# Head products of the first time block, split over the two halves of TensorE's columns

## The chip, the cores and the metric

The kernel runs on one core of one Trainium2 chip. The metric is the device time of one execution in microseconds (us). A core has five engines with a queue each: TensorE (PE in the profile; PEld is its weight load), VectorE (DVE), ScalarE (ACT), GpSimd (POOL) and SyncE (SP, which only issues transfers here). They share SBUF; TensorE writes its results to PSUM, eight banks of 128 partitions x 512 float32.

## What is computed

The reference is one block of a sequence model, on 8 batch elements of 256 tokens with 128 features: an attention-like layer built from long convolutions, a layer norm, a feed-forward part with ternary weights (128 to 512 to 512 to 512 to 128, SiLU gate and two GELUs), and a second layer norm. The part that the change touches is the second convolution:

```
kv = kq * vv                    # per head: outer product over 16 head dims, 8 x 8
y = irfft(rfft(kv, n) * rfft(ssm_kernel, n))[..., :l]     # along the tokens, one filter per h
y = y + kv * D[:, None]
y = (q5 * y).sum(axis=1)
```

The kernel does this causal convolution in the time domain: for each of the H = 16 filters a Toeplitz matrix (with D on its diagonal) is multiplied with kv.

## The kernel before

**Tiling.** The 256 tokens are two time blocks of P = 128, the 8 batch elements two halves of 4 (`CT`), which gives four chunks c = 0 to 3. Chunks 0 and 1 are the first time block of the two batch halves, chunks 2 and 3 the second. Per chunk there are 8 pairs of filters (p). A head step `head c p` (lines 798 to 813) makes one bank of PSUM: for each of the two filters h of the pair it multiplies the 128x128 Toeplitz block `t[:, 0:P]` (the stationary operand, 128 input tokens by 128 output tokens) with the 256 columns of kv that belong to h (4 batch elements x 64). The operands are full float32. For chunks 2 and 3 a first product with the far block `t[:, P:]` and the kv of the first time block is accumulated into the same bank (line 811), and line 812 adds the near one; for chunks 0 and 1 line 812 stands alone. In the trace of one float32 product there are two LDWEIGHTS and two MATMULs.

**Around a head step.** GpSimd makes kv per pair (line 426). For chunks 0 and 1 all of it is kept (`kv0a`, `kv0b`), for chunks 2 and 3 it goes to four rotating buffers, so that a later kv step waits for the head step four places before it (`full(pool, ("head", ...))`, line 423). VectorE multiplies the bank with q (`qy`, line 616) and sums (`ys`, line 625). After eight pairs of a chunk come two transposes and the output projection on TensorE (`ytr` line 820, `wo` line 828), the residual and the layer norm on VectorE, GpSimd and ScalarE, another transpose (`x1tr`, line 841), and the feed-forward products (`up`, `hid`, `down`: line 852; the last ones lines 870 to 890). In front of the head steps TensorE does the projections (`qkv`, lines 775 and 777) and the spectral transforms (`fwd` line 784, `inv` line 797) of the first convolution, whose products are formed on VectorE (line 606) and GpSimd (lines 401 and 414).

**Order.** Each engine runs its steps in an order written out by hand (`PE_ORDER`, `DVE_ORDER`, `ACT_ORDER`, `POOL_ORDER`); nothing is reordered when it runs. In `PE_ORDER` each step names its PSUM bank, and `into` (line 711) waits until the former content of the bank is read. The head steps of chunks 0 and 1 stand there in these unbroken stretches: 0 0 and 0 1; 0 2 to 0 6; 0 7; 1 0; 1 1 to 1 4; 1 5 and 1 6; 1 7. Between them are `fwd`, `inv`, `qkv`, `ytr`, `wo` and one small product, `wtest` (line 834), which has one column of weights. Signals are counted on one semaphore a kind: `made["head"]` is raised by the last matmul of a head step (line 813).

Of the kernel before, what the change touches and what calls it, by code (L numbers as in the profile page):

```python
# [13 lines left out]
P = 128  # L14
# [4 lines left out]
HALF = 2  # L19
# [102 lines left out]
def build(nc, a):  # L122
# [23 lines left out]
    with ExitStack() as ctx:  # L146
# [142 lines left out]
        def upto(kind, c):  # L289

            return max(n for s, n in nth.items() if s[:2] == (kind, c))

        def qkv_of(c):
            return max(nth["qkve", c * CT + i] for i in range(CT))
# [14 lines left out]
        def tiles(c):  # L309
            return tok[:, c, 0, :].rearrange("p (b e) -> p b e", b=CT)  # L310
# [4 lines left out]
        def kv_of(c, p):  # L315
            return kv0[c][:, p, :] if c < HALF else kv1[:, ((c - HALF) * PAIRS + p) % KVR, :]
# [393 lines left out]
        def _(pe):  # L710
# [44 lines left out]
            def attention(s):  # L755
                if s[0] == "spec":
                    pe.wait_ge(kk_ready, 1)
                    out = into(s)

                    for part in (0, 1):  # L760
# [4 lines left out]
                        ins = nc.tensor.matmul(far, dft[:, f], kkT[:, P:], start=False, stop=True)  # L765
                    ins.then_inc(made["spec"], 1)
                elif s[0] == "qkv":
                    t = s[1]
                    if nth[s] == 1:
                        pe.wait_ge(loaded["wqkv"], 16)  # L770
                    piece = next(i for i, (lo, hi) in enumerate(XT_PIECES) if lo <= t < hi)
                    pe.wait_ge(loaded[f"xT{piece}"], 16)
                    out = into(s)[:, 0:3 * P]

                    nc.tensor.matmul(out[:, 2 * P:], xT[:, t, :], wqkv[:, 2 * P:], start=True, stop=True)  # L775
                    pe.wait_ge(back_ready, nth["xrev", piece])
                    nc.tensor.matmul(out[:, 0:2 * P], xTb[:, t, :], wqkv[:, 0:2 * P], start=True, stop=True)\  # L777
                        .then_inc(made["qkv"], 1)
                elif s[0] == "fwd":
                    _, c, part = s  # L780
                    pe.wait_ge(loaded["spec"], 16)
                    pe.wait_ge(qkv_ready, qkv_of(c))
                    out = into(s)
                    nc.tensor.matmul(out, dft[:, part * P:(part + 1) * P], tok[:, c, 0, :], start=True, stop=True)\
                        .then_inc(made["fwd"], 1)
                elif s[0] == "inv":
                    _, c, r = s
                    if r == 0:
                        out = into(s)
                        pe.wait_ge(loaded["idft"], 16)  # L790
                    out = psum[:, bank[s][0], :]
                    if c < HALF:
                        pe.wait_ge(add_ready, nth["add", c, r])
                    else:
                        pe.wait_ge(addx_ready, nth["addx", c, r, 2])
                    x = (prod if c < HALF else xs)[c % 2][:, 2 * r, :]
                    nc.tensor.matmul(out, idft[:, r, :], x, start=(r == 0), stop=(r == 1)).then_inc(made["inv"], 1)  # L797
                elif s[0] == "head":
                    _, c, p = s
                    pe.wait_ge(loaded[f"toep{2 * p // QH}"], 16)  # L800
                    if c >= HALF:
                        pe.wait_ge(loaded[f"far{2 * p // QH}"], 16)
                    pe.wait_ge(kv_ready, max(nth["kv", n, p] for n in (c, c % HALF)))
                    out = into(s)
                    for h in range(2):
                        def head(x):
                            return x.rearrange("p (b h m) -> p b h m", b=CT, h=2)[:, :, h, :]

                        t = toep[:, 2 * p + h, :]
                        if c >= HALF:  # L810
                            nc.tensor.matmul(head(out), t[:, P:], head(kv_of(c - HALF, p)), start=True, stop=False)  # L811
                        ins = nc.tensor.matmul(head(out), t[:, 0:P], head(kv_of(c, p)), start=(c < HALF), stop=True)  # L812
                    ins.then_inc(made["head"], 1)
                elif s[0] == "ytr":
                    c = s[1]
                    pe.wait_ge(y_ready, upto("ys", c))
                    pe.wait_ge(const_ready, 5)
                    out = into(s)
                    for b in range(CT):
                        ins = nc.tensor.transpose(out[:, b * P:(b + 1) * P], y[:, c % 2, b, :], ident[:])  # L820
                    ins.then_inc(made["ytr"], 1)
                elif s[0] == "wo":
                    c = s[1]
                    pe.wait_ge(yT_ready, nth["yT", c])
                    pe.wait_ge(loaded["small"], 16 * SMALL)
                    out = into(s)
                    for b in range(CT):
                        ins = nc.tensor.matmul(out[:, b * P:(b + 1) * P], yT[:, c % 2, b * P:(b + 1) * P], woT[:],  # L828
                                               start=True, stop=True)
                    ins.then_inc(made["wo"], 1)  # L830
                elif s[0] == "wtest":
                    pe.wait_ge(wsum_ready, SEGS)
                    out = into(s)
                    nc.tensor.matmul(out[0:1, 0:SEGS], ones[:], wsum[:], start=True, stop=True)\
                        .then_inc(made["wtest"], 1)
                elif s[0] == "x1tr":
                    c = s[1]
                    out = into(s)
                    for b in range(CT):
                        pe.wait_ge(norm0_ready, CT * (nth["nrm", c] - 1) + b + 1)  # L840
                        ins = nc.tensor.transpose(out[:, b * P:(b + 1) * P], tiles(c)[:, b, :], ident[:])
                    ins.then_inc(made["x1tr"], 1)
# [56 lines left out]
            start = next(i for i, s in enumerate(pe_steps) if s[0] == "up")  # L899
# [4 lines left out]
            for s in pe_steps[:start]:  # L904
                attention(s)
# [3 lines left out]
            with pe.If(flag == 0):  # L909
                for s in pe_steps[start:]:  # L910
                    attention(s)
                    feed_forward(s, True)
            with pe.Else():
                for s in pe_steps[start:]:
                    attention(s)
                    feed_forward(s, False)
# [73 lines left out]
```

## Time and profile before

| what | value |
| --- | --- |
| median of 2 timed runs | 174.87 us (174.52 and 175.21) |
| span of the profiled execution, first to last instruction | 173.0 us |
| mean granted TensorE clock in it | 0.995 of full speed |
| TensorE busy | 164.4 us (95%), 790 matmuls, 790 weight loads |
| VectorE, ScalarE, GpSimd busy | 125.0, 99.4 and 79.8 us |

The span is what the profiled execution shows from its first instruction to its last; a time of its own that includes what lies around it is not given for it, so it stands beside the timed runs. Records of matmuls are pipelined: the record of one lasts longer than the distance to the next, so a group of n back to back lasts n slots and one tail. The record of a weight load lies beside the matmul before it.

### The profile page before, as it was taken

The page shows a single profiled execution, that of the slowest core. Times are in us where ns is not written, and L with a number is a line of the kernel's source. Part 1 is how long each engine was busy: PE and PEld are TensorE (multiplying, and loading weights), DVE is VectorE, ACT ScalarE, POOL GpSimd, SP SyncE. Part 2 cuts the span into 40 slices and gives each one's busy share as a digit, 9 for nine tenths or more (in the row PEclk, how much of TensorE's full clock was granted, in tenths as well). Part 3 has the DMA queues.
Part 4 walks back from the last instruction along what each step waited for, and adds up shares of the span by engine and source line. Part 5 has one row for each costly group of instructions (what it writes and reads, how often), then busy time and mean ns, then how long its engine had stood idle before and what let it go on. Part 6 is the DMA issues. An engine that isn't in the chain of part 4 may idle for free.

```text
span 173.0 us, 2538 instructions
## 1 busy us (share of the span) xinstructions
PE 164.4 (95%) x790; PEld 132.8 (77%) x790; DVE 125.0 (72%) x258; ACT 99.4 (57%) x163; POOL 79.8 (46%) x88
## 2 busy tenths in 40 slices
PE   6999998999999999999999999999999999999960
PEld 2877575757988885888888888888888888899950
DVE  1349999999999997992537989672499975341651
ACT  2260699011125319646479975768999987773320
POOL 2008699999998994980201442203008610000221
PEclk9999999999999999999999999999999999999997
DMA  4999993010000000000000000000000100000021
GB/s 122 342 288 416 314 273 97 0 30 35 0 0 4 0 0 2 0 0 4 2 0 0 0 4 0 32 29 0 4 0 2 63 0 0 0 0 4 0 99 34
DMA packets 8271, 9.51 MB, mean 55 GB/s; under 512 B 896, under 2 KB 6336, under 8 KB 8256
## 3 DMA queue, kind: packets, MB, share of 16 engines
q1 hardware_dynamic: 7824, 8.86, 16.2%
q10 hardware_dynamic: 432, 0.45, 0.8%
q8 instruction: 9, 0.15, 0.4%
q14 instruction: 6, 0.05, 0.1%
HBM read 8.23 MB, written 1.07 MB: 54 GB/s over the span
## 4 chain that ended last, share of the span: by engine, by line
PE 72%; POOL 13%; DVE 5%; issue 5%; ACT 2%; POOLq 1%; DVEq 0%; ACTq 0%
PE psum L852 44%; PE psum L812 9%; PE psum L811 6%; POOL kv0a L426 5%; POOL xs_b L414 4%; POOL xs_a L414 3%; PE psum L888 2%; PE psum L903 2%; PE psum L828 2%; PE psum L777 1%; DVE prod_a L606 1%; DVE xs_a L606 1%; DVE tok L591 1%; PE psum L797 1%; PE psum L775 1%
## 5 line engine op out<-in xcount | busy, mean ns | idle before, releaser
L852 PE MATMUL psum<-hidden,wr 128*128 128x512 f32 (+1 forms) x312 | 67.6, 372 | 0.0
L852 PEld LDWEIGHTS psum<-hidden,wr 128*128 128x128 f32 x312 | 54.2, 189 | 9.7
L665 DVE TENSOR_TENSOR hidden<-ring,hidden 128x512 fp32r<-128x512 f32 x36 | 27.0, 764 | 23.3 <-ACT hidden L552 23.3
L532 ACT ACTIVATE ring<-psum,scales 128x512 f32<-128x512 f32 x44 | 29.8, 688 | 18.7 <-PE psum L852 18.3
L552 ACT ACTIVATE hidden<-ring 128x512 fp32r<-128x512 f32 x44 | 26.7, 630 | 2.7 <-DVE ring L659 2.2
L426 POOL TENSOR_TENSOR kv<-tok,k 128x512 f32<-128x512 f32 x16 | 16.7, 1070 | 19.1 <-PE psum L812 16.8
L625 DVE TENSOR_REDUCE y<-qy 128x64 f32<-128x512 f32 x32 | 20.7, 672 | 0.1
L616 DVE TENSOR_TENSOR qy<-psum,tok 128x512 f32<-128x512 f32 x32 | 20.8, 676 | 0.0
L432 POOL TENSOR_TENSOR hidden<-ring,hidden 128x512 fp32r<-128x512 f32 x8 | 11.9, 1487 | 18.7 <-ACT hidden L552 18.7
L392 POOL TENSOR_SCALAR rstd<-mv 128x4 f32<-128x4 f32 (+1 forms) x9 | 2.5, 276 | 36.3 <-DVE mv L698 29.9
L812 PE MATMUL psum<-kv,toep 128*128 128x256 f32 x64 | 19.0, 379 | 0.0
L852 PE MATMUL psum<-x1T,wr 128*128 128x512 f32 x64 | 17.1, 407 | 0.2 <-ACT k L482 0.2
L852 PEld LDWEIGHTS psum<-x1T,wr 128*128 128x128 f32 x64 | 11.7, 188 | 2.9 <-ACT k L482 0.7
L812 PEld LDWEIGHTS psum<-kv,toep 128*128 128x128 f32 x64 | 12.2, 190 | 1.7
L659 DVE SCALAR_TENSOR_TENSOR ring<-psum,scales,ring 128x512 f32<-128x512 f32 x16 | 11.7, 744 | 2.1 <-ACT ring L532 2.1
L591 DVE TENSOR_TENSOR tok<-psum,bqkv 128x384 f32<-128x384 f32 x16 | 8.0, 550 | 5.6 <-PE psum L777 5.6
L482 ACT ACTIVATE k<-psum 128x512 f32<-128x512 f32 x4 | 2.4, 592 | 15.9 <-PE psum L797 15.9
L777 PE MATMUL psum<-wqkv,xTb 128*128 128x256 f32 x32 | 10.5, 412 | 0.0
L532 ACT ACT_TABLE_LOAD x8 | 10.3, 1283 | 0.1
L811 PE MATMUL psum<-kv0a,toep 128*128 128x256 f32 x32 | 9.5, 379 | 0.0
L811 PE MATMUL psum<-kv0b,toep 128*128 128x256 f32 x32 | 9.5, 379 | 0.0
L426 POOL TENSOR_TENSOR kv0a<-tok,k 128x512 f32<-128x512 f32 x8 | 9.3, 1188 | 0.0
(92 smaller groups left out, 237.8 us busy)
## 6 DMA issues: line engine op xcount, KB each, us to landing
w<-in_w SPq DMA_DIRECT2D x4, 704.0 KB, 8.5
toep<-lags_out SPq DMA_DIRECT2D x8, 256.0 KB, 5.5
tok<-in_x SPq DMA_DIRECT2D x4, 256.0 KB, 2.9
xT<-in_xT SPq DMA_DIRECT2D x3, 256.0 KB, 6.1
out_x<-tok SPq DMA_DIRECT2D x3, 256.0 KB, 2.5
spec<-in_spec SPq DMA_DIRECT2D x1, 385.0 KB, 5.1
xT<-in_xT SPq DMA_DIRECT2D x2, 128.0 KB, 3.9
out_x<-tok SPq DMA_DIRECT2D x2, 128.0 KB, 2.5
```

Source lines behind the costliest of these rows:

```text
L414: g.tensor_tensor(t, t, other, ALU.add if r or term == 1 else ALU.subtract)\
L426: g.tensor_tensor(kv_of(c, p).rearrange("p (n j i) -> p n j i", j=NH, i=NH), vs, ks, ALU.mult)\
L432: g.tensor_tensor(t[:, 1, b[2], :], ring_of(b), t[:, 0, b[2], :].bitcast(F32), ALU.subtract)\
L532: nc.scalar.activation(ring_of(b), src, func, scale=scale).then_inc(act_ready, 1)
L552: nc.scalar.activation(hidden[slot][:, 0, ob, :], ring_of(b), ACT.Copy).then_inc(hi_ready, 1)
L616: v.tensor_tensor(qy[:, n % 2].rearrange("p (n j i) -> p n j i", j=NH, i=NH), src.rearrange("p (n j i) -> p n j i", j=NH, i=NH), qs, ALU.m ...
L625: v.tensor_reduce(y[:, c % 2, :, p * PW:(p + 1) * PW], qy[:, n % 2].rearrange("p (b m n) -> p b m n", b=CT, m=PW), AX.X, ALU.add)\
L665: v.tensor_tensor(t[:, 1, b[2], :], ring_of(b), t[:, 0, b[2], :].bitcast(F32), ALU.subtract)\
L777: nc.tensor.matmul(out[:, 0:2 * P], xTb[:, t, :], wqkv[:, 0:2 * P], start=True, stop=True)\
L811: nc.tensor.matmul(head(out), t[:, P:], head(kv_of(c - HALF, p)), start=True, stop=False)
L812: ins = nc.tensor.matmul(head(out), t[:, 0:P], head(kv_of(c, p)), start=(c < HALF), stop=True)
L852: ins = nc.tensor.matmul(out, wt, xt, start=(i == 0), stop=(i == len(todo) - 1))
```

## The change

A head product of chunk 0 or 1 is written as two products. Each takes 64 columns of the Toeplitz block, 64 output tokens, as its stationary operand, and writes 64 partitions of the bank: 0 to 63 and then 64 to 127. The moving operand is the same 256 columns of kv for both, with all 128 input tokens. Chunks 2 and 3 are as before, and so are all waits, banks and the one semaphore increment, which the last half product carries.

```diff
                         if c >= HALF:
                             nc.tensor.matmul(head(out), t[:, P:], head(kv_of(c - HALF, p)), start=True, stop=False)
-                        ins = nc.tensor.matmul(head(out), t[:, 0:P], head(kv_of(c, p)), start=(c < HALF), stop=True)
+                        if c >= HALF:
+                            ins = nc.tensor.matmul(head(out), t[:, 0:P], head(kv_of(c, p)), start=False, stop=True)
+                            continue
+                        for lo in (0, P // 2):
+                            half = slice(lo, lo + P // 2)
+                            ins = nc.tensor.matmul(head(out)[half], t[:, half], head(kv_of(c, p)), start=True,
+                                                   stop=True)
                     ins.then_inc(made["head"], 1)
```

## Rows read from the trace of the kernel before

**Rows 1.** The page: span, TensorE's busy time, and granted clock in 40 slices.
```profile
span 173.0 us, 2538 instructions
...
PE 164.4 (95%) x790; PEld 132.8 (77%) x790; DVE 125.0 (72%) x258; ACT 99.4 (57%) x163; POOL 79.8 (46%) x88
...
PEclk9999999999999999999999999999999999999997
```

**Rows 2.** The chain of waits, from 36.6 us: start us, us, what.
```profile
36.64 1.28 POOL xs_a L414
...
38.06 1.96 PE psum L797 x4
40.01 3.45 PE psum L812 x16
...
43.90 1.73 PE psum L812 x8
...
46.52 0.86 PE psum L812 x4
47.39 0.43 PE psum L811 x2
...
54.47 0.04 POOL kv L426
...
68.00 1.67 PE psum L852 x6
```

**Rows 3.** Who waited for whom, whole span: GpSimd's kv steps; us, times, longest.
```profile
POOL kv L426 <- PE psum L812: 16.8, 3, 8.9
```

**Rows 4.** Order of time, TensorE's matmuls: start us, us to the last one's end, count.
```profile
22.74 1.89 PE L812 MATMUL psum<-kv0a,toep 128*128 128x256 f32 x8
24.47 1.88 PE L784 MATMUL psum<-tok,spec 128*128 128x512 f32 x4
26.28 0.19 PE L834 MATMUL psum<-wsum,ones 128*1 128x4 f32 x2
26.40 1.99 PE L812 MATMUL psum<-kv0a,toep 128*128 128x256 f32 x8
29.10 3.00 PE L812 MATMUL psum<-kv0a,toep 128*128 128x256 f32 x12 [0.70 <-DVE prod_a L606]
...
34.31 1.03 PE L812 MATMUL psum<-kv0a,toep 128*128 128x256 f32 x4
...
36.89 1.03 PE L812 MATMUL psum<-kv0b,toep 128*128 128x256 f32 x4
38.06 1.96 PE L797 MATMUL psum<-xs_a,idft 128*128 128x512 f32 x4
```

**Rows 5.** Line 812's instructions: durations ns min/median/max, first and last start.
```profile
L812 PEld LDWEIGHTS psum<-kv0a,toep x32: 186/190/190, 22.5 to 34.7; 128*128 128x128 f32 x32
L812 PE MATMUL psum<-kv0a,toep x32: 379/379/483, 22.7 to 35.0; 128*128 128x256 f32 x32
...
L812 PE MATMUL psum<-kv0b,toep x32: 379/379/382, 36.9 to 47.0; 128*128 128x256 f32 x32
```

**Rows 6.** Line 834's instructions, with one column of weights: the same columns.
```profile
L834 PEld LDWEIGHTS psum<-wsum,ones x2: 79/80/82, 26.3 to 26.3; 128*1 128x1 f32 x2
L834 PE MATMUL psum<-wsum,ones x2: 167/167/167, 26.3 to 26.3; 128*1 128x4 f32 x2
```

**Rows 7.** Order of time, weight loads behind 24.25 us, with idle time before each.
```profile
24.90 0.19 PEld L784 LDWEIGHTS psum<-tok,spec 128*128 128x128 f32 x1 [0.24 <-issue]
25.33 0.19 PEld L784 LDWEIGHTS psum<-tok,spec 128*128 128x128 f32 x1 [0.24 <-issue]
```

## The prediction

> **What bounds the kernel now.** I read the busy times first [rows 1]: TensorE works for 164.4 of the 173.0 us span, far ahead of every other engine. A busy share can mislead where records overlap, so the second view is the chain of waits [rows 2]. From 38.06 us to about 54.3 us it lies on TensorE without a break; it leaves for GpSimd (the kv products and the spectral sums of the fourth chunk), comes back to TensorE at 68.00 us and stays there nearly to the end. That GpSimd stretch is no independent clock: GpSimd's kv products of the later chunks wait 16.8 us in total for TensorE's head products, because they reuse four buffers [rows 3]. So whatever TensorE loses before 54 us, the last stages start later by. There is one exception, the stretch before 38.06 us, where the chain runs through GpSimd and TensorE has some idle time. How much, I take from the order of time [rows 4].
>
> **What a head product costs now.** One float32 product of 128x128 weights with 256 moving columns shows as two weight loads and two matmuls [rows 5]. The 16 matmuls of a run of head steps take 3.45 us in the chain [rows 2], so one takes a slot of 0.216 us, although its record lasts 0.379 us; the 0.163 us between is a tail that the next matmul covers. In the two chunks of the first time block there are 16 head steps, so 32 products and 64 matmul records [rows 5].
>
> **What the change does, part by part.** It removes those 64 matmuls and 64 loads of 128 columns and puts 128 matmuls and 128 loads in their place, each load of 64 columns. The moving side stays 256 columns for each, so a half product has no reason to be shorter than 0.216 us per slot. Everything hangs on whether the two halves of the array run at the same time. No row of this trace shows it, for every large product fills the array. The bounds are nothing, if a half always runs under another, and 64 more slots, if none does. No gain is in it: each half of the columns must still stream two slots for each product, as the whole array does now. No wait, no semaphore and no work of another engine is added; the count is raised by the last half product alone, and so DVE's qy step can start no earlier than before. The 128 further instructions are fetched in advance while matmuls of 0.216 us run, so I take them at nothing; what would lose that cover is a matmul shorter than the issue of its instructions, and the one-column matmuls, 167 ns long, are started two within the 0.12 us between the starts at 26.28 and 26.40 [rows 4, 6], so issue is well below a slot.
>
> **The order inside a product.** TensorE takes its instructions in program order: first half, load and matmul twice; then second half, load and matmul twice. The two matmuls of one half use the same columns and cannot overlap. If halves are independent, the second matmul of half one runs beside the first of half two, and the second of half two beside the first matmul of the next product. A product then needs two slots in the long run, as now, and each unbroken stretch of such products needs one slot more, 0.216 us, for its open end.
> The Trainium skill (TensorE: Matmul & The Clock Gate, What overlaps and what doesn't) says the same of order: matmuls start and end in program order. Its section Measured speedup vs the span model gives 2.38 times for three column tiles, which is overlap; it does not say in which number format, and no row here shows it. By that page the halves would overlap.
>
> **Slack before 38.06 us** [rows 4]. The transforms from 24.47 end at 26.35, less the tail at 26.19; the next head matmul starts at 26.40 and is longer by a weight load (its record is the longest of its line, 483 ns, 0.104 us over the median [rows 5]), and the small test products take some 0.05 us: 0.27 us idle. Head products from 26.40 end, less the tail, at 28.23; the next begin at 29.10 plus 0.08 of load: 0.94 us, a wait for DVE. From 36.89 they end at 37.76; the inverse transform starts at 38.06, with its load at 38.13: 0.37 us. Together 1.58 us.
>
> **Stretches** [rows 2, 4]. Chunk 0: from 22.74 (8 records), from 26.40 and, after the idle time, from 29.10 (20 records), from 34.31 (4). Chunk 1: from 36.89 (4), then in the chain 16, 8 and 4 records from 40.01, 43.90 and 46.52. What comes before 29.10 falls into 1.21 us of idle time and costs nothing. From 29.10 to 38.06 there are three stretches: 3 x 0.216 = 0.65 us, less the 0.37 us idle: 0.28 us. Behind 38.06 three more: 0.65 us, all on the chain. Sum of the open ends: 0.93 us.
>
> **Weight loads.** A load of 128 columns that nothing hides costs 0.104 us [rows 5]; one of a single column lasts 80 ns against 190 ns [rows 6], so each column is worth 0.87 ns and a load of 64 columns some 56 ns less: uncovered, about 0.05 us. In the rows a load begins only when the matmul before it begins: the loads at 24.90 and 25.33 start 0.43 us apart, with the loader idle 0.24 us between though it had nothing to do [rows 7]. If that one-ahead rule holds across halves, the load of each half's first matmul starts only with the matmul that it should run beside, and is exposed: twice 0.052 us a product. If it may go further ahead, because the other half's weights are free, it is hidden. The ends are 0 and 10 x 0.104 + 14 x 0.104 = 2.5 us for the 24 products from 29.10 on. The row speaks for the upper end, but it is of loads that share the whole array; I take the middle, 1.25 us.
>
> **The sum.** 0.93 + 1.25 = 2.2 us more. The span of 173.0 us becomes 175.2; the two timed runs, 174.52 and 175.21 us, stand 1.5 to 2.2 us above the profiled span, which I keep: 174.87 + 2.2 = **177.1 us**. The case's own range is 174.9 (nothing shows) to 178.3 (all loads exposed: 0.93 + 2.5 = 3.4).
>
> **Rival one: the halves run one after the other, slower.** The mechanism sits on TensorE's head products alone: the array, or the stream that feeds float32 columns to it, serves one matmul at a time, whichever columns it fills; the same comes out if the second half product is not placed on its own half, so that the change does not do what it says. Then 64 slots are added. 36 of them fall before 38.06: 36 x 0.216 = 7.78 us less the 1.58 us idle, 6.2 us. 28 fall behind it: 6.05 us. Together 12.25 us, **187.1 us**. It decides from about 16 serial slots behind the slack on, where 2% is passed. For it: a slot of 0.216 us for 256 columns at the full clock of 2.4 GHz [rows 1] is about two clocks a column, so something in the float32 path is already taken twice per column. Against it: the same array passes float32r products of 512 columns six in 1.67 us from 68.00 on, 0.28 us or less each [rows 2], so the stream of 4-byte columns can go about twice as fast as these products use it, which leaves room for a second stream.
>
> **Rival two: halves overlap, but each change between whole and half array empties the engine.** Each change would show the tail of 0.163 us and an uncovered load of 0.104 us, 0.27 us. From 29.10 on there are six stretches and eleven changes that no idle time covers: 3.0 us on top of the forecast, **180.1 us**. In the trace the only neighbour is the test product with one column: it starts at 26.28 while the record of the transform before it runs to 26.35, and behind it only the load is exposed [rows 4, 6]. That speaks against a full emptying, though it is one place and the smallest shape.
> The Trainium skill (TensorEngine Tiling (Array Packing), Key Properties) states that changing the tiling mode drains TensorE. By that rule this rival would hold; the one row that may be such a change does not show it.
>
> **Rival three: serial halves and emptied changes** give 187.1 + 3.0 = 190.1 us. **Rival four: faster.** The halved loads would have to shorten something now bound by loads; the head products' loader is idle part of every slot (0.190 in 0.216 us), so I see at most tenths of a microsecond, and more than 2% (3.5 us) only through a shift among the other engines that I cannot name.
>
> **Chances.** Overlap without emptying 0.43, serial 0.38, overlap with emptying 0.10, serial with emptying 0.05, faster 0.04. The forecast is the likeliest, 177.1 us. About 2%, 3.5 us, is what a measurement of this kernel can tell from no change, that is up to 178.4 us: the whole first case lies within it at its own range, the other three are above it. So faster 0.04, within 0.43, slower 0.53: the likeliest single case is no change, though the slower ones together hold more. The range must take in the serial case; with the low end at 174.8 and the high end at 188.5, room for a few exposed loads on the serial sum, it leaves out the last two cases and the edges of the others.
>
> **What the new profile would show.** Overlap: two half records start within a few hundredths of a microsecond of each other in each slot, the head stretches of chunk 1 last 3.45, 1.73 and 0.86 us plus 0.2 to 1.1 us, and chunk 2 begins at 47.4 plus 1 to 3.4 us. Serial: the same stretches take 6.9, 3.45 and 1.7 us, half matmuls stand 0.216 us apart, TensorE's idle time before 29.10 is gone, and chunk 2 begins at about 59.6 us. Emptying: 0.27 us between the last whole and the first half matmul. Load exposure: in a product, pairs start 0.27 instead of 0.216 us apart. The prediction is wrong if a half product's slot is longer than 0.216 us, if the time behind 54 us does not shift as a whole, or if the loads of 64 columns cost more than those of 128.

## The result and the profile after

The changed kernel takes 176.82 us (median of 2 runs, 176.71 and 176.93) against 174.87 us before: 1.0106 times the time, 95% interval 1.0064 to 1.0148. It is slower, by less than the 2% that I called the limit. The forecast was 177.1 us. In a later set of runs, both kernels on one chip, the same kernel stood at 176.13 against 174.64 us, 1.0084 (1.0051 to 1.0116). The two intervals overlap; the second rests on more runs.

The page of the changed kernel answers to [rows 1]: 64 more matmuls and loads, a span 1.9 us longer, the same granted clock but for the last slice.

```profile
span 174.9 us, 2666 instructions
...
PE 166.7 (95%) x854; PEld 129.6 (74%) x854; DVE 125.2 (72%) x258; ACT 99.4 (57%) x163; POOL 79.8 (46%) x88
```

The chain of waits (start us, us, what) answers to [rows 2]. Line 817 is now the half products, 811 and 813 are the products of chunks 2 and 3, 858 the feed-forward.

```profile
12.18 1.89 DVE prod_a L606 x3
...
29.49 2.99 PE psum L817 x24
...
38.99 1.91 PE psum L797 x4
40.91 3.60 PE psum L817 x32
44.51 0.59 PE psum L826 x4
45.10 1.88 PE psum L817 x16
46.98 1.09 PE psum L834 x8
48.06 1.01 PE psum L817 x8
49.08 0.63 PE psum L811 x2
...
56.36 0.04 POOL kv L426
...
69.89 1.65 PE psum L858 x6
```

The stretch of 32 half matmuls takes 3.60 us where 16 whole ones took 3.45 [rows 2], those of 16 and 8 take 1.88 and 1.01 against 1.73 and 0.86: each 0.15 us more, however long it is. So the halves overlap fully, two to a slot of 0.216 us. What follows a stretch is longer too: the first pair of line 811 takes 0.63 us here and the pairs behind it 0.43. The first product of chunk 2 stands at 49.08 us against 47.39, +1.69 us, and with those 0.20 us +1.89; the feed-forward behind the layer norm at 69.89 against 68.00, +1.89; the span ends +1.9. The shift of 54 us is handed through to the end, as [rows 2 and 3] promised.

Not all of the 1.9 us is the change. The chain's first DVE work stands at 12.18 us here and, as the chain of the kernel before shows, 0.39 us earlier there:

```profile
11.79 1.89 DVE prod_a L606 x3
```

No head product has run by then. In the twelve kernels of the experiments this row stands between 11.36 and 11.89 us, at 11.70 in the changed kernel run again, so 12.18 is a late start of that one execution. From it on, the profile leaves 1.5 us, which is what the later runs give (176.13 - 174.64 = 1.49 us).

Line 817's instructions (durations ns min/median/max, first and last start) and the order of time at one change into halves and one back:

```profile
L817 PEld LDWEIGHTS psum<-kv0a,toep x64: 132/137/137, 23.2 to 35.5; 128*64 128x64 f32 x64
L817 PE MATMUL psum<-kv0a,toep x64: 379/379/430, 23.2 to 35.7; 128*64 128x256 f32 x64
```

```profile
40.31 0.59 PE L797 MATMUL psum<-xs_a,idft 128*128 128x512 f32 x1
40.84 0.65 PE L817 MATMUL psum<-kv0b,toep 128*64 128x256 f32 x4
...
44.12 0.39 PE L817 MATMUL psum<-kv0b,toep 128*64 128x256 f32 x2
44.44 0.33 PE L826 MATMUL psum<-ident,y 128*128 128x128 f32 x1
```

A half matmul's record is as long as a whole one's [rows 5], 379 ns, in the median; the longest, 430, carries an uncovered load of 64 columns, 0.051 us. The transform that starts at 40.31 has 512 columns and so holds the array for 0.43 us, to 40.74; the first half matmul's record starts at 40.84, 0.09 to 0.10 us later, and is 0.05 us longer by its load. So a change into halves costs 0.095 + 0.05 = **0.145 us**. Two half matmuls start at 44.12 within 0.01 us (their group of two lasts 0.39 us, one record and 0.01 us), and hold the array to 44.34; the transposes start at 44.44 with 0.06 us of load: 0.15 us. Where products of 128 columns with a longer load follow, the load is 0.10 us and the change back costs 0.093 + 0.104 = **0.197 us**. One change in and one back make 0.342 us for an unbroken stretch, whatever its length.

### The profile page after: what moved, and what is told of

The parts are those of the page before. It is cut to its first block, busy times and chain, and to the rows that moved or that the text cites. A ratio compares the mean times of both kernels' runs of the same rounds, so it can differ in the third digit from the quotient of the medians.

```text
span 174.9 us, 2666 instructions
## 1 busy us (share of the span) xinstructions
PE 166.7 (95%) x854; PEld 129.6 (74%) x854; DVE 125.2 (72%) x258; ACT 99.4 (57%) x163; POOL 79.8 (46%) x88
## 4 chain that ended last, share of the span: by engine, by line
PE 73%; DVE 10%; POOL 5%; DMA 3%; issue 2%; ACT 2%; ACTq 1%; POOLq 0%; DVEq 0%
PE psum L858 44%; PE psum L817 7%; PE psum L811 6%; PE psum L813 6%; POOL xs_b L414 4%; DMA kd<-in_kd 3%; DVE tok L591 3%; DVE prod_a L606 2%; PE psum L797 2%; PE psum L894 2%; PE psum L834 2%; DVE prod_b L606 1%; DVE xs_a L606 1%; PE psum L784 1%; PE psum L826 1%
```

## The experiments

The theories. **A**: each half of the columns takes its own matmuls, the two run side by side for nothing, and the loss is paid per change between whole and half array. **B**: matmuls start strictly in program order, so that the loss lies in open ends and in loads that come too late, as my forecast had it. **C**: what runs side by side is the two matmuls of one half product. The variants rewrite the loop of the head step, where `whole(h)` is the code of before and `part(h, lo)` one half product, with output partitions from `to`. Ratios are to the kernel before in the same runs.

**Order of the halves.** Both filters' products of one half first, then the other half.

```diff
-for h in range(2):
-    for lo in (0, P // 2):
-        ins = part(h, lo)
+for lo in (0, P // 2):
+    for h in range(2):
+        ins = part(h, lo)
```

> Chunks 0 and 1: the two half products of one half of the columns (both filters of the pair) come first, then the two of the other half, so four matmuls of one half stand in program order before the first of the other. Theory A (the queue looks past several matmuls and fills both halves): pairs start within 0.01 us as before, a head step keeps 4 slots, about 176.8 us. Theory B (matmuls start in program order, only neighbours overlap): a step takes about 6 to 7 slots, the 16-slot stretch of chunk 1 grows from 3.6 to some 5.2 us, and the kernel takes about 181 to 184 us.

175.90 us, 1.0076 (1.0045 to 1.0107). Its order of time:

```profile
40.58 3.73 PE L819 MATMUL psum<-kv0b,toep 128*64 128x256 f32 x32
```

The same stretch in the changed kernel:

```profile
40.84 3.67 PE L817 MATMUL psum<-kv0b,toep 128*64 128x256 f32 x32
```

The stretch takes as long as there, but for 0.06 us by which one half falls behind the other. In its first 0.26 us, the window from 40.50 to 40.84, the order of time has two records of the stretch:

```profile
40.58 0.44 PE L819 MATMUL psum<-kv0b,toep 128*64 128x256 f32 x2
```

Two records that start within 0.01 us of each other are one of each half, since those of one half stand 0.216 us apart (next experiment). The second of them is the fifth matmul of the program order. So a half's first matmul starts while three matmuls of the other half that stand before it in the program have not started. B fails: my order inside a product was wrong. Program order holds here within a half and not across the two.

**One half alone.** Chunks 0 and 1 compute tokens 0 to 63 only.

```diff
-    for lo in (0, P // 2):
-        ins = part(h, lo)
+    ins = part(h, 0)
```

> Chunks 0 and 1 compute only the products for output tokens 0 to 63; the 64 to 127 of the block are left out. Theory A (a pair is one matmul of each half; the two matmuls of one half use the same columns and follow each other): each product keeps its two slots of 0.216 us, single records 0.216 us apart, time as the changed kernel, about 176.8 us. Theory C (the pair that starts together is the two matmuls of one half product): a product takes one slot, the stretch of chunk 1 halves to 1.8 us, time about 171 us.

175.95 us, 1.0074 (1.0050 to 1.0097).

```profile
40.35 3.67 PE L819 MATMUL psum<-kv0b,toep 128*64 128x256 f32 x16
```

Half the work takes the same 3.67 us: 16 records in 16 slots. The two matmuls of one half follow each other, C falls, and the second half costs nothing that the timing shows.

**Both on the same columns.** Both half products write partitions 0 to 63.

```diff
-        ins = part(h, lo)
+        ins = part(h, lo, to=0)
```

> Chunks 0 and 1: both half products are written to output partitions 0 to 63, so both use the same half of the columns; output tokens 64 to 127 are left out. Theory A: nothing can overlap, 64 slots of 0.216 us more, 187 to 189 us; this is the price of the serial case. Theory C: as the changed kernel, 176.8 us.

188.88 us, 1.0817 (1.0788 to 1.0846), 14.1 us over before.

```profile
47.13 7.12 PE L819 MATMUL psum<-kv0b,toep 128*64 128x256 f32 x32
...
54.77 3.67 PE L819 MATMUL psum<-kv0b,toep 128*64 128x256 f32 x16
...
59.45 1.94 PE L819 MATMUL psum<-kv0b,toep 128*64 128x256 f32 x8
```

The same instructions with the same loads now take one slot each: 32 records in 7.12 us. This is the serial rival, priced. My sum of 12.25 us has already spent all of TensorE's idle time, so the changes from 29.10 us on count in full, 1.9 us (they are added up below): 14.1 us, as measured. The changes before 29.10, some 0.3 us, are not in it, so the agreement is good to a few tenths and no better.

**Every other product split.**

```diff
-    for lo in (0, P // 2):
-        ins = part(h, lo)
+    if h == 1:
+        ins = whole(h)
+    else:
+        for lo in (0, P // 2):
+            ins = part(h, lo)
```

> Chunks 0 and 1: only the first filter of each pair is split in halves, the second is a whole product, so half the half products and 16 stretches instead of 7. Theory A (the loss is paid per change between whole and half array, 0.145 us into halves and 0.197 us back): 12 stretches behind the idle time, 12 x 0.342 = 4.1 us less 0.4 us idle, about 178.6 us. Rival (the loss is paid per half product, in loads or open ends): half of it, about 175.8 us.

178.43 us, 1.0207 (1.0178 to 1.0236): +3.6 us for half as many half products as in the changed kernel. Expected were 3.7 us by the changes and about 1.0 us by the half products. A loss per half product or per load is out; it goes with the number of changes.

```profile
41.46 0.65 PE L819 MATMUL psum<-kv0b,toep 128*64 128x256 f32 x4
42.05 0.70 PE L813 MATMUL psum<-kv0b,toep 128*128 128x256 f32 x2
42.68 0.65 PE L819 MATMUL psum<-kv0b,toep 128*64 128x256 f32 x4
```

A head step lasts 42.68 - 41.46 = 1.22 us here instead of 4 x 0.216 = 0.86: 0.36 us for one change there and one back. The change back lies inside a head step, where no wait for a semaphore stands: the half products hold the array to 41.46 + 0.05 + 0.43 = 41.94, and the whole one starts at 42.05. So the 0.1 us ahead of the load is not a wait.

**Quarters.** Four products of 32 tokens.

```diff
-    for lo in (0, P // 2):
-        ins = part(h, lo)
+    for lo in range(0, P, P // 4):
+        ins = part(h, lo, P // 4)
```

> Chunks 0 and 1: each head product as four products of 32 output tokens on the four quarters of the columns. Theory A (every column group has its own queue of matmuls; the loss is per change of shape): four matmuls start within some 0.02 us in each slot of 0.216 us, the 16-slot stretch of chunk 1 stays at about 3.6 us, the change into quarters is cheaper by the smaller load (0.03 instead of 0.05 us), about 176.6 us. Rival (only two matmuls run at once): 64 slots more, about 188 us.

176.29 us, 1.0082 (1.0048 to 1.0117).

```profile
40.23 3.66 PE L819 MATMUL psum<-kv0b,toep 128*32 128x256 f32 x64
...
L819 PE MATMUL psum<-kv0a,toep x128: 376/379/403, 22.7 to 35.1; 128*32 128x256 f32 x128
```

64 matmuls in the 16 slots: four at once are as free as two. Uncovered loads of 128, 64 and 32 columns show as 104, 51 and 24 ns: the longest record less the median, in [rows 5] and in the rows of lines 817 and 819.

Quarters show a second thing. Beside the one-column test product there is no change to pay:

```profile
26.45 0.17 PE L849 MATMUL psum<-wsum,ones 128*1 128x4 f32 x1
26.46 0.41 PE L819 MATMUL psum<-kv0a,toep 128*32 128x256 f32 x2
```

The first quarters start 0.01 us behind the test product's first matmul and ahead of its second. With whole products the next record stands 0.12 us behind the test product's start [rows 4], and with halves too (27.14 behind 27.02). As far as this one place shows, products of 1 and of 32 columns count as the same shape.

**Chunk 1 alone, chunk 0 alone.**

```diff
+    if c != 1:      # in the other kernel: c != 0
+        ins = whole(h)
+        continue
```

> Only chunk 1 is split, chunk 0 has whole products. Theory A (0.342 us per stretch, idle time takes the first): four stretches, 4 x 0.342 less 0.4 us idle = 1.0 us more than before, about 175.8 us. Rival (the loss lies in the steps of chunk 0, whose results DVE waits for): no difference from before.

> Only chunk 0 is split, chunk 1 has whole products. Theory A: the stretches before 29 us are hidden by idle time, from there one change back (0.197 us) and one stretch (0.342 us) less 0.4 us idle, 0.1 to 0.2 us more than before, about 175.0 us, and no difference that the timing can tell. Rival (per half product, evenly over both chunks): 175.8 us.

Chunk 1: 175.45 us, 1.0051 (1.0028 to 1.0073), +0.8 us where 1.0 was expected. Chunk 0: 174.73 us, 1.0004 (0.9990 to 1.0019), no difference that the timing can tell. Chunk 0 has as many half products, so the rival's 0.9 us lies outside the interval; its changes fall mostly into TensorE's idle time [rows 4].

**The second time block instead, and all four chunks.** The far and the near product of chunks 2 and 3 are split, and chunks 0 and 1 are whole, or split as well.

```diff
-    ins = whole(h)
+    for lo in (0, P // 2):
+        half = slice(lo, lo + P // 2)
+        nc.tensor.matmul(head(out, h)[half], t[:, P + lo:P + lo + P // 2], far, start=True, stop=False)
+        ins = nc.tensor.matmul(head(out, h)[half], t[:, half], near, start=False, stop=True)
```

> Chunks 0 and 1 whole; in chunks 2 and 3 the far and the near product are split in halves instead: twice the half products, nine stretches, none with idle time to hide in. Theory A (per change): 9 x 0.342 = 3.1 us, about 177.9 us. Rival (per half product, 128 instead of 64): about 178.8 us. If accumulation into a half needed the other half, the stretches would be longer than 0.216 us a slot.

> All head products of all four chunks are split in halves. Theory A (per change): behind the idle time 14 stretches, because step 1 7 and the steps 2 0 to 2 3 now stand together; 0.197 + 13 x 0.342 - 0.37 = 4.3 us, about 179.1 us. Rival (per half product, three times as many as in the changed kernel): 3 x 1.95 = 5.9 us, about 180.7 us.

The second block alone: 177.31 us, 1.0151 (1.0118 to 1.0184), +2.7 us. All: 178.34 us, 1.0219 (1.0188 to 1.0249), +3.9 us. Both lie under the rival's 3.9 and 5.9 us and also, by 0.4 us each, under A's 3.1 and 4.3 us. Two places are seen where TensorE had idle time to give that my sum did not count. In the kernel before, order of time:

```profile
59.17 1.27 PE L852 MATMUL psum<-x1T,wr 128*128 128x512 f32 x4
60.28 1.02 PE L797 MATMUL psum<-xs_b,idft 128*128 128x512 f32 x2
...
64.40 1.27 PE L852 MATMUL psum<-x1T,wr 128*128 128x512 f32 x4
65.74 1.13 PE L797 MATMUL psum<-xs_b,idft 128*128 128x512 f32 x2
...
67.06 0.71 PE L852 MATMUL psum<-x1T,wr 128*128 128x512 f32 x2
68.00 1.67 PE L852 MATMUL psum<-x1T,wr 128*128 128x512 f32 x6 [0.23 <-ACT k L482]
```

In the one with the second block split:

```profile
65.92 1.20 PE L872 MATMUL psum<-x1T,wr 128*128 128x512 f32 x4
66.95 1.02 PE L797 MATMUL psum<-xs_b,idft 128*128 128x512 f32 x2
...
68.17 2.15 PE L872 MATMUL psum<-x1T,wr 128*128 128x512 f32 x8
```

The first place is the inverse transform at 65.74. It starts 1.34 us behind the four feed-forward matmuls before it, where the one at 60.28 starts 1.11 us behind the same four, and its record is 0.11 us longer by an uncovered load: 0.34 us idle. In the split kernel its record has the 1.02 us of a covered load. The second place is the 0.23 us ahead of the feed-forward step at 68.00; in the split kernel the eight stand without a gap. The same holds for the kernel that splits all. Less these 0.57 us, A gives 2.5 and 3.7 us, against 2.7 and 3.9 measured; the 0.2 us left are less than the intervals. These two kernels alone would not decide between the theories: at the 1.49 us that the changed kernel loses in its same-chip runs (next experiment), the rival would say 3.0 and 4.5 us, and 3.0 lies within the interval of the first, 2.1 to 3.2 us. What decides is the kernel with every other product split, and the two with one chunk.

In the kernel that splits all, step 1 7 and the steps 2 0 to 2 3 stand together, and no gap is between them:

```profile
47.66 1.08 PE L829 MATMUL psum<-kv0b,toep 128*64 128x256 f32 x8
48.58 0.65 PE L827 MATMUL psum<-kv0a,toep 128*64 128x256 f32 x4
```

48.58 is 47.66 plus 0.05 of load and four slots.

**The changed kernel again**, for a comparison in the same runs.

> The changed kernel once more, beside the others on the same chip: 176.8 us, its ratio to before 1.011; it is there so that the others can be compared with it in the same runs.

176.13 against 174.64 us, 1.0084: 1.49 us.

**One stretch less.** The changed kernel with another order of four steps.

```diff
-head 1 4 @3; ytr 0 @4; head 1 5 @2; head 1 6 @6; wo 0 @4; head 1 7 @7;
+head 1 4 @3; head 1 5 @2; head 1 6 @6; ytr 0 @4; head 1 7 @7; wo 0 @4;
```

> The changed kernel with the transposes of chunk 0 behind head step 1 6 and the output projection behind head step 1 7, so that the steps 1 1 to 1 6 are one stretch: one stretch less behind the idle time, the same products. Theory A: from the start of the head step 1 1 to the first product of chunk 2 0.34 us less than in the changed kernel (8.2 us there), time about 0.3 us less, which the timing alone may not tell. Rival (per half product): no change in that stretch, apart from what the other order costs.

175.93 us, 1.0063 (1.0043 to 1.0083).

```profile
40.46 5.40 PE L817 MATMUL psum<-kv0b,toep 128*64 128x256 f32 x48
...
48.39 0.60 PE L811 MATMUL psum<-kv0a,toep 128*128 128x256 f32 x2
```

From step 1 1 to the first product of chunk 2 it is 48.39 - 40.46 = 7.93 us. In the changed kernel it is 49.01 - 40.84 = 8.17 and 0.10 us of load that the record at 49.01 begins with (its pair lasts 0.70 us there, 0.60 here): 0.34 us less, with the same products. The time itself cannot tell it from the changed kernel, and the trace shows why the gain need not arrive. The transposes of chunk 1 now wait for VectorE:

```profile
55.72 0.66 PE L826 MATMUL psum<-ident,y 128*128 128x128 f32 x4 [0.26 <-DVE y L625]
```

They start 0.42 us behind the end of the slot before them (55.30). In the changed kernel they follow the product before them without a gap (56.02 behind 55.59 + 0.43). The kernel is still slower than the kernel before.

**The test product with 128 columns.** The kernel before, all head products whole.

```diff
-ones = sb("ones", [P, 1])
+ones = sb("ones", [P, P])
-nc.tensor.matmul(out[0:1, 0:SEGS], ones[:], wsum[:], start=True, stop=True)
+nc.tensor.matmul(out[:, 0:SEGS], ones[:], wsum[:], start=True, stop=True)
```

> The kernel before, with all head products whole; only the small test product gets 128 columns of ones as its weights instead of one column, and writes 128 partitions. Theory A (the gap of 0.09 us ahead of a first load is the price of a change of shape, and the test product paid it twice): the load of the test product starts less than 0.03 us after the slot of the transform before it, and the load of the next head product starts under the test product, without 0.09 us between. Rival (the gaps there are semaphore waits of that product): they stay. The time is that of before in both cases, since idle time follows.

174.66 us, 1.0001 (0.9984 to 1.0018). Its weight loads and matmuls in order of time:

```profile
25.67 0.30 PEld L834 LDWEIGHTS psum<-wsum,ones 128*128 128x128 f32 x2 [0.58 <-ACT wbits L488]
25.89 1.60 PEld L812 LDWEIGHTS psum<-kv0a,toep 128*128 128x128 f32 x8
...
24.04 1.88 PE L784 MATMUL psum<-tok,spec 128*128 128x512 f32 x4
25.76 0.30 PE L834 MATMUL psum<-wsum,ones 128*128 128x4 f32 x2
25.92 1.97 PE L812 MATMUL psum<-kv0a,toep 128*128 128x256 f32 x8
```

The transforms end, less the tail, at 24.04 + 1.88 - 0.163 = 25.76, and there the test product starts, its load 0.09 us before under the running transform. In the kernel before, the end is 26.19 and the one-column product starts, load and all, at 26.28 [rows 4]: the 0.09 us of a change of shape. With 128 columns they are gone, and the head product's load, at 25.89, starts beside the test product's second matmul. The semaphore waits that I could have blamed are the same in both kernels. So the price stood in the trace before, and my argument misread it.

## Why the prediction was right, and which steps of it failed

**The total** was near: 2.2 us forecast, 1.95 us measured and 1.49 us in the same-chip runs. The frame held: the halves overlap, and TensorE's loss before 54 us moves everything behind it. The terms that were added up to 2.2 us did not hold. The 0.93 us for open ends measured nothing, the 1.25 us for loads measured 0.83, at other places than I had them, and the gap of 0.09 us at each change, taken at nothing, measured 1.03 us, of all of which idle time took 0.37. That the sum came near is luck.

**The bounds** held: overlap gives a half product away for nothing, and the serial end, 12.25 us, was measured as 14.1 us with its changes. The argument against the serial rival, that float32r columns pass faster, is not tested; four at once show that the room was larger than it said.

**The order inside a product, and the open ends (0.93 us), failed.** I had the second half wait in program order for both matmuls of the first. The chunk-1 stretches would have needed a slot more each, 0.216 us; they need 0.145 us more, and that is the change into halves. The order-of-halves experiment shows a half starting ahead of three matmuls of the other, so there is no open end to pay.

**The weight loads (1.25 us) failed, in size: they cost nothing within a stretch.** [rows 7] did bear out that a load starts only with the matmul before it, but each half has that rule to itself: at the start of each pair both next loads start too, and every slot is 0.216 us. One uncovered load a change is all that is paid, 0.05 us for 64 columns (my 0.05 from [rows 5 and 6] was right) and 0.10 us for 128. From 29.10 on that is 5 x 0.051 into halves, 5 x 0.104 back and 0.06 for the transposes: 0.83 us.

**Emptying at each change, rival two, was nearer the truth than its chance of 0.10.** The price exists, but it is 0.09 us and a load, not the whole tail of 0.163 us and a load of 128 columns. My sum for it, eleven changes at 0.27 us, becomes 0.197 + 5 x 0.342 = 1.91 us, less 0.05 us for the transposes' shorter load, 1.86 us, less the 0.37 us idle before 38.06: 1.49 us. The same-chip runs measured 1.49 us, with an interval of 0.9 to 2.0 us, so to the hundredth that is chance; the profiled shift, 1.89 us at the feed-forward less the late start of 0.39, says 1.5 as well. The Trainium skill (TensorEngine Tiling (Array Packing), Key Properties) has the mode switch drain the engine; the runs agree that it costs, and show the next load starting 0.07 us before the last record ends (0.163 - 0.09). The ends of matmul records are modelled, though, so no run here shows whether the array is empty by then.

**The reading of the neighbour [rows 4 and 6] failed.** I took the one-column product as evidence against any price, since its record begins before that of the transform ends. In these rows each record overlaps the next by its tail; the distance to look at is from the end of the slot, 26.19, to the next start, 26.28, and 26.28 to 26.40 behind it. The 0.27 us that I booked there as idle time was in good part this price.

**The slack** held: [rows 4] left 1.21 us before 29.10, and splitting chunk 0 alone cost nothing measurable. The row at 29.10 has one more gap that I did not count. Twelve matmuls back to back with their load would last 11 x 0.216 + 0.379 + 0.08 = 2.84 us, and the row says 3.00. The changed kernel's 24 last 2.99 there, so this wait stays and takes nothing from the sum.

**DVE and the instruction count**, taken at nothing, held: DVE's busy time is 125.2 against 125.0 us, and quarters, with three matmuls more for each whole one, keep the slot.

## What to carry to other kernels

In this kernel, products split by output columns share a slot at no cost as long as they stand together. What is paid is each boundary to a product of another shape, here 0.15 us in and 0.15 to 0.20 us back. So count the boundaries on the path, and not the products. Splitting a product that already fills the array buys nothing, because each half needs as many slots as the whole (the experiment with one half alone). To see such a price in a trace that already holds one odd-shaped product, measure from the end of the slot before it (start of the record plus the usual distance) to its start, not from the ends of records.

## What the runs showed of the hardware that I had not expected

A half of the array starts a matmul while three matmuls of the other half, earlier in the program, have yet to start (3.73 us for 32 records against 3.67 in the plain order). Four quarters run at once: 64 float32 matmuls of 256 moving columns in 3.66 us, in the slots that 16 whole ones take, so they do the same work in the same time. A single half product pays the slots of a whole one (16 records in 3.67 us), and a change of shape costs 0.09 us beside its load even towards a product of one column, but not between one column and quarters (0.01 us between their starts).
